# Folding the norm's scale, taking out fillers and moving the gates' bias in an eight-core vision tower

### What does this kernel compute?

```python
h = patches(x) @ W.T + b                       # 64 tokens a core, 192 wide
for l in range(4):                             # a selective state-space layer
    xin, z = split(x @ in_w.T)                 # 384 wide each
    xc = silu(causal_conv4(xin))
    dt, B, C = split(xc @ xp_w.T);  dt = softplus(dt @ dt_w.T + dt_b)
    h_t = exp(dt * -exp(A_log)) * h_(t-1) + dt * xc * B     # 16 states
    y = ((h . C) + xc * Dp) * silu(z)
    x = x + layernorm(y @ out_w.T) * ln_g + ln_b
h = layernorm(h0 + x)                          # the norm ahead of the experts
# 8 experts, the top 2 of them by softmax of the router's logits
f = sum_e gate[e] * (gelu(h @ Wi[e].T + bi[e]) @ Wo[e].T + bo[e])
out = layernorm(h + f)
```

### What was edited?

Five things change. The scale of the variance becomes 2^18, its root 512 is multiplied into the gain rows (gain_copy), and rdiag's Exp loses its bias column. Fillers leave: one ahead of lnw in softplus and one after norm_out are gone, 15 become 13 ahead of the experts' norm products, and 4 become 2 ahead of the logits. The norm ahead of the experts is made with rdiag as in the layers: VectorE writes the centred rows times 512 (hcent) as soon as the mean is there, and two products with rdiag take the place of the two transposes. hpad is then computed by VectorE behind the copy to hT, from hcent and rstd, and has a semaphore of its own that dsum waits for. gate_bias moves behind the last down product, opens the group in psO, and the product with ident2 adds to it. (gtok, the gain rows of layer 3, stays as it is: that layer's norm doesn't use rdiag.)

```diff
-VAR_SCALE = 2e5
+ROOT_SCALE = 512.0
+VAR_SCALE = ROOT_SCALE ** 2
-BUSY = dict(tok=12, tok_T=1, in_first=2, x_proj=0, abs=2, softplus=1, uT=2, norm=3, in_proj=1, hT=15, logits=4)
+BUSY = dict(tok=12, tok_T=1, in_first=2, x_proj=0, abs=2, softplus=0, uT=2, norm=3, in_proj=0, hT=13, logits=2)
-        hpad = sb("hpad", [128, D + DB])
+        hpad = sb("hpad", [128, D])
+        hcent = sb("hcent", [NTOK, D + DB])
...
                 keep_busy(BUSY["hT"])
                 pe.wait_ge(h_done, 1)
-                pe.transpose(psO[:, 256:256 + NTOK], hpad[0:NTOK, 0:DA], ident[0:NTOK, 0:NTOK])
+                pe.wait_ge(rdiag_done, LAYERS)
+                pe.matmul(psO[:, 256:256 + NTOK], hcent[:, 0:DA], rdiag[:, :], start=True, stop=True)
                 pe.wait_ge(h_done, 2)
-                pe.transpose(psO[:, 256 + NTOK:256 + 2 * NTOK], hpad[0:NTOK, DA:D + DB],
-                             ident[0:NTOK, 0:NTOK]).then_inc(hT_mm, 1)
+                pe.matmul(psO[:, 256 + NTOK:256 + 2 * NTOK], hcent[:, DA:D + DB], rdiag[:, :], start=True,
+                          stop=True).then_inc(hT_mm, 1)
...
                     pe.wait_ge(gateT_done, 1)
-                    pe.matmul(down[0:NTOK, :], gateT[:, :], bo_sb[:, :], start=False, stop=False, skip_group_check=True)
+                    pe.matmul(psO[0:NTOK, 0:D], gateT[:, :], bo_sb[:, :], start=True, stop=False)
...
                 halves(down_proj, 0)
-                gate_bias()
                 up_proj(3)
...
                 halves(down_proj, 3)
+                gate_bias()
                 pe.wait_ge(dsum_done, 1)
-                pe.matmul(psO[0:NTOK, 0:D], ident2[:, :], dsum[:, :], start=True, stop=True).then_inc(y2_mm, 1)
+                pe.matmul(psO[0:NTOK, 0:D], ident2[:, :], dsum[:, :], start=False, stop=True).then_inc(y2_mm, 1)
...
-                    act.activation(gain_sb[:, :], psO[0:NTOK, 0:D], ACT.Copy).then_inc(gain_done, 1)
+                    act.activation(gain_sb[:, :], psO[0:NTOK, 0:D], ACT.Copy, scale=ROOT_SCALE).then_inc(gain_done, 1)
...
-                    act.activation(rdiag[:, :], dmask[:, :], ACT.Exp, scale=lnv[:, :], bias=root_col[:, :]).then_inc(rdiag_done, 1)
+                    act.activation(rdiag[:, :], dmask[:, :], ACT.Exp, scale=lnv[:, :]).then_inc(rdiag_done, 1)
...
-                norm_scale(LN1)
+                norm_diag(LN1)
+                act.activation(rstd[:, :], lnv[:, :], ACT.Exp, scale=-0.5).then_inc(rstd_done, 1)
...
                 norm_stats(LN1, xtok[:, :])
-                dve.wait_ge(misc_set, MISC)
-                normalize(LN1, hpad[0:NTOK, 0:D], xtok[:, :], h_done)
-                normalize(LN1, hpad[0:NTOK, D:D + DB], xtok[:, DA:D], h_done)
+                dve.wait_ge(mv_done, LN1 + 1)
+                for dst, src in ((hcent[:, 0:D], xtok[:, :]), (hcent[:, D:D + DB], xtok[:, DA:D])):
+                    dve.tensor_scalar(dst, src, mv[:, 0:1], ROOT_SCALE, ALU.subtract, ALU.mult).then_inc(h_done, 1)
...
+                dve.wait_ge(misc_set, MISC)
+                dve.wait_ge(h_done, 1)
+                dve.wait_ge(rstd_done, 2)
+                dve.tensor_scalar(hpad[0:NTOK, :], hcent[:, 0:D], rstd[:, :], None, ALU.mult).then_inc(hpad_done, 1)
                 dve.wait_ge(logit_mm, 1)
...
                 dve.wait_ge(down_mm, 2 * PAIRS)
+                dve.wait_ge(hpad_done, 1)
                 dve.tensor_tensor(dsum[:, :], down, hpad[:, 0:D], ALU.add).then_inc(dsum_done, 1)
```

More of the change, by code:

```diff
@@ L139, in tower_program @@
         veps_col = sb("veps_col", [NTOK, 1])
-        root_col = sb("root_col", [NTOK, 1])
         dmask = sb("dmask", [NTOK, NTOK])
@@ L280, in tower_program @@
         res_mm, h_done, hT_mm, hT_done = sem("res_mm"), sem("h_done"), sem("hT_mm"), sem("hT_done")
+        hpad_done = sem("hpad_done")
         logit_mm, top_done, topi_done, topf_done = (sem("logit_mm"), sem("top_done"), sem("topi_done"),
@@ L289, in tower_program @@
         dsum_done, y2_mm, fin_done, out_done = sem("dsum_done"), sem("y2_mm"), sem("fin_done"), sem("out_done")
-        MISC = 7
+        MISC = 6
         LDLAY, LDFFN, LDEXP = 16 * 3, 16 * 7, 16 * 10
@@ L914, in _ @@
                 dve.memset(veps_col[:, :], VAR_SCALE * EPS).then_inc(misc_set, 1)
-                dve.memset(root_col[:, :], 0.5 * math.log(VAR_SCALE)).then_inc(misc_set, 1)
                 dve.memset(hpad[NTOK:2 * NTOK, :], 0.0).then_inc(misc_set, 1)
```

### What does the profiler show before the change?

How to read it: one execution, slowest core, us unless ns; L and a number is a source line. 1 busy time by engine, 2 the same in 40 slices (tenths; PEclk the granted TensorE clock), 3 DMA queues, 4 the chain that set the end, 5 groups by cost and what they waited for, 6 DMA issues and landing times.

```text
span 132.7 us, 2564 instructions; the slowest of 8 cores (131.0 to 132.7 us)
## 1 busy us (share of the span) xinstructions
PE 119.1 (90%) x877; PEld 86.8 (65%) x877; DVE 83.4 (63%) x214; ACT 67.4 (51%) x199; POOL 55.9 (42%) x85
## 2 busy tenths in 40 slices
PE   6789988997999799799979979997999999999960
PEld 2249768884976788497678849767974434646840
DVE  6626379964737996463799746379974569816121
ACT  3005878913685891268589126859811165508101
POOL 7001589940158995015799502579950000000000
PEclk9999999999999999999999999999999999999997
DMA  2996997000049799999999999700000000000000
GB/s 77 226 200 97 257 258 186 10 0 0 5 135 216 185 207 214 303 294 249 276 279 276 272 273 278 208 27 0 0 0 0 0 5 0 0 0 0 5 0 15
DMA packets 8068, 16.70 MB, mean 126 GB/s; under 512 B 1948, under 2 KB 4440, under 8 KB 8056
## 3 DMA queue, kind: packets, MB, share of 16 engines
q1 hardware_dynamic: 7256, 16.22, 48.7%
q10 hardware_dynamic: 800, 0.32, 1.3%
HBM read 16.49 MB, written 0.05 MB: 125 GB/s over the span
## 4 chain that ended last, share of the span: by engine, by line
PE 76%; ACT 8%; DVE 6%; DMA 5%; issue 2%; SPq 0%; DVEq 0%
PE psY L475 18%; PE psY L617 6%; DMA tokw_sb<-in_tok_w_dram 5%; PE psX L442 5%; PE psY L526 4%; PE psZ L366 4%; PE psO L487 4%; ACT dA L694 3%; PE psC L366 3%; PE psB L442 3%; PE psX L402 3%; PE psC L597 2%; PE psB L597 2%; PE psZ L442 2%; PE psX L419 2%
## 5 line engine op out<-in xcount | busy, mean ns | idle before, releaser
L475 PE MATMUL psY<-hs,ident 128*128 128x192 f32 x128 | 24.2, 338 | 0.1
L1073 POOL TENSOR_TENSOR hs<-hs,Cb 128x384 f32<-128x384 f32 x24 | 23.3, 996 | 0.0
L475 PEld LDWEIGHTS psY<-hs,ident 128*128 128x128 f32 x128 | 20.3, 189 | 2.1 <-POOL hs L1073 0.8
L694 ACT ACTIVATE dA<-dt,na_sb 128x60 f32<-128x60 f32 x72 | 17.8, 330 | 4.9 <-DVE dt L840 4.9
L526 PE MATMUL psY<-zeros 128*128 128x512 bf16 x58 | 17.6, 417 | 1.0 <-DVE zeros L905 1.0
L1064 POOL TENSOR_TENSOR dtA<-dt,na_sb 128x384 f32<-128x384 f32 x20 | 16.6, 850 | 1.7 <-POOL BCs L1049 1.7
L860 DVE TENSOR_TENSOR_SCAN hs<-dA,psX 128x384 f32<-128x384 f32 x12 | 11.2, 937 | 0.5
L860 DVE TENSOR_TENSOR_SCAN hs<-dA,psZ 128x384 f32<-128x384 f32 x12 | 11.3, 943 | 0.4
L700 ACT ACTIVATE dA<-dtA 128x360 f32<-128x360 f32 x20 | 9.5, 496 | 2.6 <-POOL dtA L1064 2.3
L526 PEld LDWEIGHTS psY<-zeros 128*128 128x128 bf16 x58 | 5.7, 107 | 6.6 <-issue 3.0
L1082 POOL TENSOR_TENSOR xTb<-xT,lngb_sb 96x128 f32<-96x128 f32 x4 | 1.6, 395 | 17.2 <-DVE xT L903 17.2
(11 more groups left out here) (175 smaller groups left out, 231.7 us busy)
## 6 DMA issues: line engine op xcount, KB each, us to landing
wo_sb<-in_wo_dram SPq DMA_DIRECT2D x8, 576.0 KB, 15.4
wia_sb<-in_wi_dram SPq DMA_DIRECT2D x8, 288.0 KB, 14.3
inw_sb<-in_in_w_dram SPq DMA_DIRECT2D x3, 576.0 KB, 8.0
bi_sb<-in_bi_dram SPq DMA_DIRECT2D x2, 768.0 KB
wib_sb<-in_wi_dram SPq DMA_DIRECT2D x16, 96.0 KB, 13.8
outw_sb<-in_out_w_dram SPq DMA_DIRECT2D x4, 288.0 KB, 5.9
xpw_sb<-in_xp_w_dram SPq DMA_DIRECT2D x4, 192.0 KB
wia_sb<-in_wi_dram SPq DMA_DIRECT2D x8, 96.0 KB, 14.3
```

Of the source, the lines that this page charges most:

```text
L475: mm = pe.matmul(y_in, ident[:, :], by_state(unit(hs, i), i)[:, :, n, :], start=False, stop=last, skip_group_check=True)
L694: a = act.activation(seqs(by_state(unit(dA, i), i)[:, c, n, :])[:, :, 1:T], seqs(dt[:, c, :])[:, :, 1:T], ACT.Exp, scale=na_sb[:, l, c, U0 ...
L1073: pool.tensor_tensor(by_state(unit(hs, i), i), by_state(unit(hs, i), i), Cb[:, m0:m0 + n, :].unsqueeze(1).to_broadcast([128, C, n, NTOK]), ...
```

### What were the times without the change?

| | |
|---|---|
| median of 3 runs | 134.06 us (134.04 to 134.14) |
| profiled execution, its own time | 134.5 us |
| its span on the slowest core | 132.7 us (131.0 to 132.7 over the cores) |
| PE busy | 119.1 us, 90% |
| DVE, ACT, POOL busy | 63%, 51%, 42% |
| granted TensorE clock, by core | 0.990 to 1.000 |
| chain that ended last, by engine | PE 76%, ACT 8%, DVE 6%, DMA 5% |

### What happened to the run time?

The kernel now needs 0.75% less time.

The changed kernel took 133.25 us (median of 20 runs), the kernel before 134.27 us in the same series. The ratio is 0.9925, 95% interval 0.9912 to 0.9938: about 1.0 us faster (0.8 to 1.2). The forecast was 1.26 us less, with 132.4 to 133.4 us as the range. It counted from 134.06 us; in this series the kernel before came out at 134.27, which is 0.21 of the 0.45 us between 132.8 and 133.25.

What follows compares the result with a forecast made beforehand. TensorE's chain was taken as the bound, interrupted only where norms pass VectorE and ScalarE. Terms 0.30 + 0.21 + 0 + 0.13 + 0.20 + 0.46 - 0.04 = 1.26 us took 134.06 to 132.8 us; range 132.4 to 133.4.

Steps and rivals of the forecast that it cites:

- Part 1: Three layer boundaries: rdiag's Exp without its bias column is 0.10 us shorter each, 0.30 us gained.
- Part 2: After norm_out, three times: without the filler, in_proj's first load starts 0.07 us earlier, 0.21 us gained.
- (a): Rival: layer boundaries give nothing, through free fillers or an Exp time not due to the pointer; 133.3 us, chance 0.22.
- Part 3: Ahead of lnw's matmul, four times: the filler is hidden in the wait for lnw, so removal gains 0.
- Part 4: Norm ahead of the experts: made through rdiag with two products instead of transposes, 0.13 us gained.
- Part 5: Logits: with two fillers instead of four the up product's load comes earlier, another 0.20 us gained.
- Part 6: Experts: gates times bo, moved behind the last down product, is hidden by VectorE's sum; 0.46 us gained.
- dsum's second wait: End of the experts: dsum's added wait for hpad_done costs 0.04 us on VectorE.
- (b): Rival: Exp without a named bias still reads a zero column, losing 0.10 us four times; 133.2 us, chance 0.06.
- (c): Rival: at the end, the gate product holds up the final product by 0.3 us; 133.1 us, chance 0.08.
- (d): Rival: with fewer fillers TensorE's clock falls to 1.2 GHz through the first two up products; about 137.8 us, chance 0.03.

Runs made afterwards that it cites:

- e5: Changed kernel with the order of waits turned at five places, the late semaphore first; ratio 0.9881 to the kernel before.
- e6: e5 with the filler after norm_out back; ratio 0.9854 to the kernel before.
- e1: Changed kernel with both single fillers back, ahead of lnw and after norm_out; ratio 0.9912 to the kernel before.
- e4: Changed kernel with 15 and 4 fillers back ahead of the experts' norm products and the logits; ratio 0.9932 to the kernel before.
- e2: Changed kernel with a bias column of zeros back on rdiag's Exp; ratio 0.9941 to the kernel before.
- e8: e5 with three more places' waits turned and two waits moved off xtok; 132.08 us, ratio 0.9845 to the kernel before.
- e7: Changed kernel without any filler ahead of the experts' norm products and the logits; ratio 1.0170 to the kernel before.

### Why was the prediction right, and where it was not?

**Part 1 (rdiag) held, a little smaller.** 0.09 us at each boundary and not 0.10: 0.27 for 0.30. Of the two bounds the pair lnv and rstd had the exact price, not the form with the same function.

**Part 2 (the filler after norm_out) failed.** The step "released by the copy alone it would start some 0.05 us after" the copy: 0.21 us predicted, 0.00 measured, the lower bound, and the first half of rival (a). The hand-over takes 0.11 us there, because xT's wait stands behind the weights' (e5 turned it to 0.05). And e6 shows that even with the short hand-over the filler costs nothing (23.02 us with it and without). Both readings were to be had from the earlier trace rows: the load came 0.12 us behind the copy, the same as 0.11 behind rdiag, where no filler stood.

**Part 3 (the filler ahead of lnw) held:** lnw's load 0.05 to 0.06 us behind lnw, as before, and e1 at the same period.

**Part 4 (the norm) held at 0.10 for 0.13**, and e4 shows the condition that the prediction named: 15 fillers would be in the way. Of the 0.10, the pointer's 0.08 (e2) is nearly all. Products of two passes in place of transposes cost 0.65 us from the first load (104.37) to their end (105.02), against 0.63 worked out.

**Part 5 (the logits) held at 0.19 for 0.20**, by another route: the load came 0.06 and not 0.11 us behind the copy, where the late wait is the first of two, and from there to the up products' first load it took 0.63 and not 0.56.

**Part 6 (gates times bo) held at 0.47 for 0.46**, with nothing lost at the end. The 0.04 us for dsum's second wait weren't paid: dsum starts 0.05 us behind the last down product (122.73 + 4.12 = 126.85), and in the timeline of before it does too (127.72 and 127.77). Its late semaphore is the first of two, as xtok's in e8; the wait of the earlier trace rows was the last of xtok's four. So its 0.05 us was no price for every added wait.

**The rivals.** (a) came true in its fillers and not in its pointer. (b), (c) did not occur. (d) did not occur in the change, where the clock stays at 1.00 up to the experts' end, but e7 shows that its mechanism is real at a larger dose, at 3.6 us.

The sum was 0.24 us too large (1.26 against 1.02): 0.21 from part 2 and 0.03 + 0.03 + 0.01 from parts 1, 4 and 5, less 0.05 from part 6 and dsum, 0.23 with rounding. That the time fell into the range says little for the steps: the range also held (a), (b) and (c), and 1.02 us lies about as near to (a)'s 0.75 as to the 1.26 of the forecast. What confirms parts 1, 3, 4, 5 and 6 is the length of each stage.

### What carries over to other kernels?

Before a filler is priced as a gain, ask what starts when it is gone: taking it out was worth something only where it still streamed after the operand of the next instruction had arrived (the logits' four, and 15 ahead of the faster norm). An instruction taken out of the middle of an unbroken chain and put where the same engine waits gave its full 0.47 us. And in an order written by hand, wait first for the semaphore that comes last and keep satisfied waits off the instruction: eight such edits brought 0.85 us more (132.93 to 132.08), against the 1.0 of the change.

### What did the runs show of the hardware that was not expected?

A satisfied wait isn't free. On TensorE, one ahead of the late one made the hand-over 0.11 us and not 0.05 where the late one was the last (rdiag, xT, and lnw with the wait added); one behind the late one did nothing measurable. It isn't a price for each wait: with two ahead, at layer 0's out_proj in the changed kernel, it was 0.12 (yg's end at 30.29, the load at 30.41), and with one ahead and one behind 0.06 to 0.07, at that place in e5 (29.48 to 29.55) and at layer 0's first state product (20.59 to 20.66 in the changed kernel). On VectorE xtok started 0.20 us after rstd with two satisfied waits ahead and one behind, 0.15 with three behind, 0.03 with one behind. There the chain lists waits as work of the queue. In the changed kernel, between rstd's end at 102.34 and xtok, stand the wait for rstd (L953) and the last one (L954), satisfied long before:

```profile
102.38 0.02 DVEq L953
...
102.45 0.05 DVEq L954
...
102.54 0.42 DVE xtok L955
```

What TensorE's queue does in its 0.06 us wasn't shown; for it the runs show only order, number and price. And one filler of 512 columns after norm_out was free with the long hand-over (e1) and with the short one (e6).
